# Routed experts in 128-slot blocks, sorted by expert, on three weight lanes

### Which function is being tuned?

```python
logits = xf @ gate_w.T                                   # xf: layer norm of x, 2048 x 1024 per core
_, topk_idx = jax.lax.top_k(logits + expert_bias, 2)     # 2 of 16 experts per token
topk_w = take_along_axis(sigmoid(logits), topk_idx, -1)
topk_w = topk_w / (topk_w.sum(-1, keepdims=True) + 1e-10)
gatew = (one_hot(topk_idx, 16) * topk_w[..., None]).sum(1)
for e in range(16):                                      # w1, w3: 512 x 1024; w2: 1024 x 512
    h = silu(xf @ w1[e].T + b1[e]) * (xf @ w3[e].T + b3[e])
    y = y + gatew[:, e:e + 1] * (h @ w2[e].T + b2[e])
hs = silu(xf @ sw1.T + sb1) * (xf @ sw3.T + sb3)         # shared expert, hidden width 1024
y = y + hs @ sw2.T + sb2
out = x + y
```

### What was edited?

The routed stage becomes 47 blocks of 128 slots. Slots are numbered by expert, each expert beginning at a multiple of 128, and block b belongs to the expert whose range covers it. Three lanes walk blocks 0 to 15, 16 to 31 and 32 to 46 in turn, each with its own weight buffers. Every block issues an indirect gather of its expert's weights into its lane; where the expert is the one already in the lane (or the block is past the last used one), the index is out of bounds and nothing moves. The slot table is built on chip by 32 matrix products of one-hot rows. The zero writes, the table in DRAM and the store and reload of the shared hidden rows are gone; b2 and the shared bias enter the last stage as one product of 17 rows.

```diff
-SB = 320
-TB = 256
-NOV = (2 * N - 1) // TB
-NBLK = NE + NOV
+LANES = 3
+LANE_BLOCKS = 16
+NBLK = (2 * N - NE) // 128 + NE
+NX = 4
+NY = 3
+def block_of(s):
+    return s % LANES * LANE_BLOCKS + s // LANES
...
+    W13 = [warena[:, 8192:16384], fmA[:, 0:8192], warena[:, 0:8192]]
+    W2 = [warena[:, 16384:20480], fmA[:, 8192:12288], fmA[:, 12288:16384]]
...
# GpSimd
-        for c in range(2 * NTT):
-            e.indirect_dma_start(out=slot_dr, out_offset=bass.IndirectOffsetOnAxis(ap=slots_i[:, c:c + 1], axis=0),
-                                 in_=rc["tok"][:, c:c + 1], in_offset=None).then_inc(landed("slots"), 16)
...
+        def gather_hidden(s):
+            b, lane = block_of(s), s % LANES
+            e.indirect_dma_start(out=W13[lane], out_offset=None, in_=W["w13"],
+                                 in_offset=bass.IndirectOffsetOnAxis(ap=widx[:, b:b + 1], axis=0),
+                                 bounds_check=lim, oob_is_err=False).then_inc(landed(f"w13_{lane}"), 16)
...
+        for s in range(NBLK):
+            if s + 5 < NBLK:
+                e.wait_ge(*pe.of("btr", s + 1))
+                gather_x(s + 5)
+            if s + LANES < NBLK:
+                e.wait_ge(*pe.of("bh", s, 1))
+                gather_hidden(s + LANES)
+            if 1 <= s and s - 1 + LANES < NBLK:
+                e.wait_ge(*pe.of("by", s - 1))
+                gather_output(s - 1 + LANES)
...
# SyncE
-        for x in range(NE):
-            e.dma_start(out=y_dr[384 * x + SB: 384 * (x + 1), :], in_=zero_d.partition_broadcast(384 - SB)
-                        ).then_inc(landed("yzero"), 16)
-        for i in range(NOV):
-            at = OVER + i * TB
-            e.dma_start(out=y_dr[at: at + TB, :], in_=zero_d.partition_broadcast(TB)).then_inc(landed("yzero"), 16)
...
-        for half in range(2):
-            e.dma_start(out=fmB[:, half * 8192:(half + 1) * 8192], in_=hs_dr[half]).then_inc(landed(f"hsr{half}"), 16)
...
# TensorE
+                    if j == 18:
+                        e.wait_ge(*dve.of("hots"))
+                        for c in range(2 * NTT):
+                            m = e.matmul(psF[:, 0:96], slot_hot[:, c, :], block_hot[:, c, :],
+                                         start=c == 0, stop=c == 2 * NTT - 1)
...
+        def block_hidden(s, w):
+            w13, bank = W13[s % LANES], hidden_bank(s, w)
+            if w == 0:
+                e.wait_ge(landed(f"w13_{s % LANES}"), 16 * (s // LANES + 1))
...
+            for fc in range(4):
+                m = group(bank[:, fc * 128:(fc + 1) * 128],
+                          [(w13[:, w * 4096 + dc * 512 + fc * 128: w * 4096 + dc * 512 + (fc + 1) * 128],
+                            xT[s % 2][:, dc * 128:(dc + 1) * 128]) for dc in range(NDC)])
...
+        for s in range(NBLK + 1):
+            if s < NBLK:
+                block_hidden(s, 0)
+                if s + 1 < NBLK:
+                    block_transpose(s + 1)
+                else:
+                    turn_gates(0)
+                block_hidden(s, 1)
...
+            if s >= 1:
+                block_out(s - 1)
...
# VectorE
+            e.tensor_tensor(exsame, excol, exprev, ALU.is_equal).then_inc(*dve.tick("exsame"))
+            e.tensor_scalar(exrow, excol, 128.0, rc["p"], ALU.mult, ALU.add).then_inc(*dve.tick("exrow"))
...
+            e.scalar_tensor_tensor(widx, exsame, MISS, exrow, ALU.mult, ALU.add).then_inc(*dve.tick("widx"))
```

More of the change, by code:

```diff
@@ L57 @@
 }
-SB = 320
-TB = 256
-NOV = (2 * N - 1) // TB
-NBLK = NE + NOV
[L68 to L72, removed]
+LANES = 3
+LANE_BLOCKS = 16
+NBLK = (2 * N - NE) // 128 + NE
+NSLOT = NBLK * 128
+NX = 4
+NY = 3
+MISS = 8192.0
+def block_of(s):
+    return s % LANES * LANE_BLOCKS + s // LANES
+assert sorted(block_of(s) for s in range(NBLK)) == list(range(NBLK))
 ROUTE_ROW = [
     ("rev", [16.0 - x for x in range(NE)]),
[L77 to L80, removed]
+    ("thr", [128.0 * j for j in range(16)]),
+    ("jj", [float(j) for j in range(48)]),
     ("one", [1.0] * NE),
-    ("slot0", [float(128 * t) for t in range(NTILE)]),
     ("keep", [0.0 if t == 0 else 1.0 for x in range(NE) for t in range(NTT)]),
+    ("tile", [float(t) for c in range(2) for t in range(NTT)]),
+    ("iota", [float(p) for p in range(128)]),
+    ("again", [0.0 if j % LANE_BLOCKS == 0 else 1.0 for j in range(48)]),
 ]
@@ L203, in program @@
[L203 to L207, removed]
+    gidx = keepi[:, k0 + 32:k0 + 80]
+    widx = keepi[:, k0 + 80:k0 + 80 + NBLK]
+    bo1 = keepf[:, k0 + 128:k0 + 128 + 4 * NBLK]
+    bo3 = keepf[:, k0 + 320:k0 + 320 + 4 * NBLK]
+    onehot = keepf[0:16, k0 + 512:k0 + 512 + NBLK]
@@ L208, in program @@
+    assert k0 + 560 <= 1280
     b1nat = s1a[0:16, 0:512]
     b3nat = s1c[0:16, 0:512]
[L210 to L218, removed]
@@ L219, in program @@
-    W13o, W2o = fmB[:, 0:8192], fmB[:, 8192:12288]
-    SW2 = warena[:, 8192:16384]
+    slot_hot = hbuf[:, 0:4096].rearrange("p (c q) -> p c q", q=128)
+    block_hot = warena[:, 16384:16384 + 32 * 96].rearrange("p (c q) -> p c q", q=96)
+    xg = [stage[0][:, :], stage[1][:, :], s1c[:, :].bitcast(BF16), s1a[:, :].bitcast(BF16)]
+    ybuf = [hbuf[:, 0:2048].bitcast(F32), pPT[:, :].bitcast(F32), scr8[:, 1024:2048]]
+    xT = [hbuf[:, 2048:3072], hbuf[:, 3072:4096]]
+    hT = [hbuf[:, 4096:4608], hbuf[:, 4608:5120]]
@@ L225, in program @@
-    gatewT = scr8[:, 1024:2048].bitcast(BF16)
+    ssil = [hbuf[:, 4096:5120].bitcast(F32), pPT[:, 0:1024].bitcast(F32)]
+    gateT = [xg[3], xg[0]]
+    b2all = xg[1]
     brow0 = pPT[0:1, 0:1024]
-    fmA_3d = fmA[:, :].rearrange("p (c t) -> p c t", t=N)
+    lnT_3d = [fmA[:, c * 4096:(c + 1) * 4096].rearrange("p (d t) -> p d t", t=512) for c in range(4)]
     P = nc.alloc_psum_tensor
@@ L253, in lnT, with hidden_bank, y_stored @@
     def lnT(dc, c0, c1):
-        return fmA[:, dc * N + c0: dc * N + c1]
+        at = c0 // 512 * 4096 + dc * 512 + c0 % 512
+        return fmA[:, at: at + c1 - c0]
     def hbanks(k):
         return (psA, psB) if k == 0 else (psD, psH)
[L259 to L296, removed]
+    def hidden_bank(s, w):
+        return (psA, psB, psG)[(2 * s + w) % 3]
+    def y_stored(s):
+        return landed(f"yst{s % NY}"), 16 * (s // NY + 1)
     def ybanks(ts):
@@ L466, in gather_hidden @@
[L466 to L484, removed]
@@ L486, in gpsimd_program, with gather_x @@
-        e.wait_ge(landed("yzero"), 16 * (NE + NOV))
-        e.wait_ge(*pe.of("sh3", 0, 3, 3))
-        cast_hidden(0)
-        e.wait_ge(*pe.of("slT"))
+        lim = e.to_reg(N - 1)
+        assert NE * 128 == N
+        def gather_x(s):
+            b = block_of(s)
+            e.indirect_dma_start(out=xg[s % NX], out_offset=None, in_=ln2_dr,
+                                 in_offset=bass.IndirectOffsetOnAxis(ap=gidx[:, b:b + 1], axis=0),
+                                 bounds_check=lim, oob_is_err=False).then_inc(landed(f"xg{s % NX}"), 16)
@@ new lines, in gather_hidden, with gather_output @@
+        def gather_hidden(s):
[3 more added lines that the diff above has]
+                                 bounds_check=lim, oob_is_err=False).then_inc(landed(f"w13_{lane}"), 16)
+        def gather_output(s):
+            b, lane = block_of(s), s % LANES
+            e.indirect_dma_start(out=W2[lane], out_offset=None, in_=W["w2"],
+                                 in_offset=bass.IndirectOffsetOnAxis(ap=widx[:, b:b + 1], axis=0),
+                                 bounds_check=lim, oob_is_err=False).then_inc(landed(f"w2_{lane}"), 16)
@@ L490, in gpsimd_program @@
         for i in range(7):
             e.wait_ge(landed(f"ln2s{i}"), LN2_STORES[i])
-        for i in range(3):
-            e.memset(xg[0][i], 0.0).then_inc(*pool.tick("xz0", i))
-        e.memset(xg[1][0], 0.0).then_inc(*pool.tick("xz1", 0))
+        e.memset(xg[0], 0.0).then_inc(*pool.tick("xz", 0))
+        e.memset(xg[1], 0.0).then_inc(*pool.tick("xz", 1))
         e.wait_ge(*dve.of("gidx"))
@@ L510, in gpsimd_program @@
+        e.wait_ge(*pe.of("sh3", 0, 3, 3))
         gather_hidden(0)
         gather_output(0)
-        e.wait_ge(*pe.of("btr2", 0))
+        e.wait_ge(*pe.of("bsel"))
+        e.memset(xg[2], 0.0).then_inc(*pool.tick("xz", 2))
+        e.memset(xg[3], 0.0).then_inc(*pool.tick("xz", 3))
+        e.wait_ge(*pool.last())
         gather_x(2)
[L514 to L517, removed]
-            if b % 2 == 0 and b + 3 < NBLK:
-                e.wait_ge(*pe.of("btr", b + 1))
-                gather_x(b + 3)
-            if b >= 1:
-                scatter_y(b - 1, 1)
-            if b % 2 and b + 3 < NBLK:
-                e.wait_ge(*pe.of("btr2", b + 1))
-                gather_x(b + 3)
-            if b % 2 and x + 1 < NOV:
-                e.wait_ge(*pe.of("bh", b))
-                gather_hidden(x + 1)
-            if b % 2 == 0 and x + 2 < NE and x + 2 not in PRECAST:
-                e.wait_ge(*pe.of("bh", b))
-                cast_hidden(x + 2)
-            if b == NBLK - 3:
```

(226 more changed lines are left out.)

241 lines of the change are left out of this document (58 added, 183 removed).

### What does the profiler show before the change?

How to read it: one execution, slowest core, us unless ns; L and a number is a source line. 1 busy time by engine, 2 the same in 40 slices (tenths; PEclk the granted TensorE clock), 3 DMA queues, 4 the chain that set the end, 5 groups by cost and what they waited for, 6 DMA issues and landing times.

```text
span 1077.1 us, 15518 instructions; the slowest of 8 cores (1020.9 to 1077.1 us)
## 1 busy us (share of the span) xinstructions
PE 886.9 (82%) x5509; PEld 484.5 (45%) x5509; DVE 436.3 (41%) x751; ACT 281.4 (26%) x470; POOL 246.7 (23%) x254
## 2 busy tenths in 40 slices
PE   0648999968999729957988889998898998893997
PEld 0323333334544304435655556565565665551332
DVE  4755534464547202212422333333333333332687
ACT  1564233534332101122322222222222222220000
POOL 0000000000000640272323233233233323213351
PEclk9868999988999959988988999999999999996999
DMA  8999999998553006088767885777787677857797
GB/s 265 178 140 105 104 107 98 99 109 152 100 101 76 4 6 152 21 176 185 121 135 160 187 179 113 149 150 163 175 186 153 118 143 161 172 129 281 252 324 284
DMA packets 45572, 159.16 MB, mean 148 GB/s; under 512 B 17321, under 2 KB 17655, under 8 KB 40251
## 3 DMA queue, kind: packets, MB, share of 16 engines
q0 software_dynamic: 25424, 86.10, 42.6%
q1 hardware_dynamic: 15403, 57.40, 27.2%
q10 hardware_dynamic: 4672, 14.68, 3.8%
HBM read 285.53 MB, written 73.46 MB: 333 GB/s over the span
## 4 chain that ended last, share of the span: by engine, by line
PE 50%; DMA 32%; issue 6%; DVE 4%; another core or an unknown queue 4%; POOL 3%; ACT 1%; SPq 0%; DVEq 0%; ACTq 0%; POOLq 0%
DMA fmB<-w,hbuf 24%; PE psB L647 5%; PE psA L647 5%; PE psC L659 4%; PE psD L660 4%; DMA warena<-woT 4%; PE psF L659 4%; PE psH L660 3%; PE psG L647 3%; DMA xres<-x_in 3%; PE psD L647 2%; PE psH L647 2%; PE psF L795 2%; PE psC L835 2%
## 5 line engine op out<-in xcount | busy, mean ns | idle before, releaser
L481 POOL DMA_INDIRECT y_dr<-warena,hbuf x30 | 30.5, 1017 | 164.6 <-DVE warena L1525 152.6
L437 POOL DMA_DIRECT2D warena<-sw x2 | 1.1, 527 | 270.7 <-PE psE L666 270.7
L1524 DVE COPY warena<-psC 128x512 f32<-128x512 f32 (+1 forms) x39 | 26.9, 690 | 85.5 <-PE psD L660 85.5
L1524 DVE COPY warena<-psF 128x512 f32<-128x512 f32 (+1 forms) x39 | 26.9, 690 | 82.9 <-PE psH L660 82.9
L462 POOL DMA_INDIRECT stage<-ln_dr,hbuf x32 | 32.2, 1007 | 118.7 <-PE psE L666 113.2
L666 PE MATMUL psE<-idbf,stage 128*128 128x128 bf16 x368 | 30.6, 231 | 33.1 <-DVE stage L1232 31.9
L647 PE MATMUL psG<-fmB 128*128 128x256 bf16 x320 | 42.3, 276 | 14.6 <-DMA fmB<-w,hbuf 14.6
L1162 ACT COPY hbuf<-psE 128x1024 bf16<-128x1024 bf16 (+1 forms) x48 | 41.7, 870 | 42.2 <-PE psE L666 42.2
L659 PE MATMUL psC<-fmB 128*128 128x512 bf16 x60 | 27.5, 458 | 25.5 <-DMA fmB<-w,hbuf 25.5
L560 POOL DMA_INDIRECT fmA<-y_dr,hbuf x32 | 36.8, 1151 | 50.7 <-DVE xres L1559 38.1
L659 PE MATMUL psF<-fmB 128*128 128x512 bf16 x60 | 27.6, 460 | 23.9 <-DMA fmB<-w,hbuf 23.9
(11 more groups left out here) (408 smaller groups left out, 2089.6 us busy)
## 6 DMA issues: line engine op xcount, KB each, us to landing
warena<-w POOLq DMA_DIRECT2D x8, 2048.0 KB
fmA<-w POOLq DMA_DIRECT2D x8, 2048.0 KB
y_dr<-warena SPq DMA_DIRECT2D x32, 512.0 KB, 9.0
y_dr<-c_zero SPq DMA_DIRECT2D x15, 1024.0 KB, 72.3
warena<-w POOLq DMA_DIRECT2D x8, 1024.0 KB
fmA<-w POOLq DMA_DIRECT2D x8, 1024.0 KB, 13.2
out<-xres ACTq DMA_DIRECT2D x16, 512.0 KB
warena<-sw POOLq DMA_DIRECT2D x3, 2048.0 KB, 17.3
```

The lines of the kernel that those rows point to most:

```text
L481: e.indirect_dma_start(out=y_dr, out_offset=bass.IndirectOffsetOnAxis(ap=sidx[0:n, c:c + 1], axis=0), in_=ybuf[r][0:n, :], in_offset=None, ...
L1524: e.tensor_copy(ybuf[u % 4][0:n, 0:512], pc[0:n, :]).then_inc(*dve.tick("yev0", b, i))
```

### What were the times without the change?

| | |
|---|---|
| time, median of 3 runs | 1072.18 us (1071.81 to 1075.56) |
| profiled execution, span of its slowest core | 1077.1 us |
| spans of the 8 cores in it | 1020.9 to 1077.1 us |
| TensorE matmul busy | 886.9 us (82%) |
| TensorE weight load busy | 484.5 us (45%) |
| VectorE, ScalarE, GpSimd busy | 436.3, 281.4, 246.7 us |
| chain that ended last, by engine | PE 50%, DMA 32%, issue 6%, DVE 4% |
| DMA moved | 159.16 MB |

### What happened to the run time?

New time over old: 0.8837, so faster.

| | before | after |
|---|---|---|
| time, median of 4 runs each | 1073.31 us | 951.2 us (948.76 to 953.44) |
| profiled execution, span of its slowest core | 1077.1 us (core 7) | 951.6 us (core 2) |
| first routed product | 490 us | 414 us |
| first routed product to the end of the last one | 484 us | 450 us |
| from there to the end | 103 us | 88 us |

The ratio is 0.8837, 95% interval 0.8779 to 0.8896: 122 us faster. The three lower rows are from the two profiled executions. Of their 125.5 us, 76 us lie ahead of the routed stage, only 34 us in it and 15 us behind it.

What follows compares the result with a forecast made beforehand. The prediction took DMA weight loads, 370 us against 340 us of TensorE work and incompletely overlapped, to bound the routed stage. It summed 425 us before, 395 us in and 75 us behind it to 895 us, forecasting 890 us, 825 to 960.

Steps and rivals of the forecast that it cites:

- the new limit: Routed stage: DMA weight loads, 370 us, set its length rather than tensor work, 340 us.
- 425 us before the routed stage: Ahead of the routed blocks: the stage starts near 425 us instead of 490.
- 395 us in it: Routed blocks: 370 us of loads that overlap incompletely with the block work, about 395 us.
- TensorE: 7.2 us per block, 340 us in all: Routed stage: 72 products of 0.076 us and 8 of 0.22 us per block, 47 blocks take 340 us.
- DMA: 23 us of all engines for one load with the rows and stores beside it; 370 us in all: Routed stage: about 18 loads take 415 us, less some 45 us for three landing during the shared expert.
- Incomplete overlap: 25 us: Routed stage: lanes reload only after their last block and skipped gathers queue behind real ones, so 370 us becomes about 395.
- The stop in the slot scatter and the 30 us behind the shared expert go: Before the routed stage: the 29.87 us scatter stop and 30 us before the first routed product both go.
- Zero writes delayed the woT load by perhaps 10 us: Before the routed stage: without zero writes the 42.01 us load shrinks by perhaps 10 us.
- Last stage: 100 us shrink to 75 us: Behind the routed stage: 100 us shrink by the 17.14 us reload and 32 products of 0.22 us, to 75 us.
- The way to slower that the forecast named: Routed stage: 47 blocks each wait out a gather, 14.5 us unoverlapped, 680 us; time 1,180 us; slower had chance 0.04.

### Why was the prediction nearly right, and where it was too fast?

The forecast was 890 us (825 to 960); measured 951 us. The direction, the new limit and the range held, the range near its upper end. But the sum in its terms, 425 us before the routed stage, 395 us in it and 75 us behind it, 895 us in all, came out as 414 + 450 + 88 = 952 us on the slowest core: 11 us less before the stage, 55 us more in it and 13 us more behind it.

The main cause of the measured outcome has two parts. First, the routed stage begins 76 us earlier (414 instead of 490 us): the slot table is made by products in 1.5 us instead of 32 scatters, from 354 to 393 us, beside which VectorE did nothing for 29.9 us and TensorE 6.4 us of work in that time; the 30 us between the shared expert and the first routed product are gone, as the first weights now load while the shared expert still runs (DMA share 0.93 and more from 375 us on); and the shared expert itself starts 19 us earlier. This first part is read from the two traces; no run put the scatters or the late load back alone. Second, the routed stage itself gains only 34 us (484 to 450 us) although TensorE's work in it drops from 434 to 270 us, because the weight loads, which read float32, now fill the DMA engines (share 0.87). Reading the reloads as bfloat16 instead, in a variant with evenly spaced loads, took the time from 934 to 823 us; with no reloads at all it was 803 us.

- *TensorE: 7.2 us per block, 340 us in all.* Too high as the bound it was: a block takes 5.74 us, 47 take 270 us. A hidden product costs 1.79 us/32 = 0.056 us, not 0.076 us, since the 0.076 us, taken from the transposes' busy time, had each group's drain in it: eight transposes are listed with 0.61 us, but the next product begins 0.44 us after the first of them. It did not matter, for TensorE was not the limit.
- *DMA: 23 us of all engines for one load with the rows and stores beside it; 370 us in all.* This step failed by size. The number of loads was near (about 18 forecast, 17 on the slowest core), but not their price: with loads spread evenly, the DMA share was 0.99 and one load with the rows and stores of three blocks took 27.2 us. On the slowest core loads, rows and stores took 0.87 x 432 + 1.01 x 20 = 396 us of all engines in the routed stage, 26 us more than forecast.
- *Incomplete overlap: 25 us.* This one failed by size as well: it was 450 - 396 = 54 us of idle DMA, 29 us more. The kind was right: a lane reloads only when its last block is done. With three reloads in a row and then six blocks without one the kernel took 979 us, with evenly spread ones 934 us, and the routing's own order lies between with 951 us.
- *The stop in the slot scatter and the 30 us behind the shared expert go.* Right: TensorE was busy 14.6 us of 360 to 401 us before, and after there is no such hole; the first routed product now waits 1.6 us. What held VectorE during the scatters the trace does not name ("another core or an unknown queue").
- *Zero writes delayed the woT load by perhaps 10 us.* The load shrank from 42.0 to 29.6 us. With 20 MB of zero writes put back alone it took 37.8 us, but the time was 949.6 us, so the delayed load in itself gave nothing. Whether the slower zero writes of before (72 us to land on its slowest core, 48 us in that run) made its shared expert start 19 us later, no run shows. The forecast of 425 us came near with a term whose worth is open, so its nearness is in part luck.
- *Last stage: 100 us shrink to 75 us.* It went from 103 to 88 us. The reload of the shared rows is gone, but the stage shrank by 15 us and not by 25 us. TensorE is busy 69 of the 88 us, and from 885 us on the chain passes mostly through gathers of result rows (11.9 and 9.1 us the longest) and VectorE's sums, at a DMA share of 0.86. What sets this stage was not tried; without reloads it took 93 us.

The way to slower that the forecast named, a gather waited out in each of 47 blocks, did not come: there were 15 waits for w13, 125 us in all.

In the variant with evenly spaced loads the 27.2 us from one load to the next hold 6.29 MB of float32 weights read, 3 x 0.26 MB of rows read and 3 x 0.52 MB of results written: 8.65 MB, 318 GB/s per core with all eight cores loading. The Trainium skill's page "HBM Reference", section "Specifications (TRN2)", puts the share of a core whose neighbour streams too at about 358 GB/s; the trace's 318 GB/s lies 11% below it. In the last stage of the change a trace goes above it: 377 GB/s from 905 to 945 us at a DMA share of 0.99, where nothing is cast, while other cores end their work (the first at 920.9 us). Whether HBM or the core's own DMA engines end this, no run here tells apart.

### What carries over to other kernels?

Padding that is taken out of the matmuls pays only until the loads beside them become the limit. Price a load by the bytes it reads, before the cast, with the rows and stores of the work it serves, and compare with the work between two loads: here, with even spacing, 27 us against 17 us. An order of loads that spreads them is worth the idle share of the DMA engines (44 us between the extremes), while halving the bytes is worth more (111 us on top of even spacing). A copy in bfloat16 made inside the kernel is not free, though: the cast of four of the sixteen experts kept the DMA engines busy from 60 to about 165 us (share 0.92 and more), so all sixteen would take some 400 us of them (an estimate from that run), far more than the idle time there (share 0.02 from 100 to 200 us). The variant shows what the float32 bytes cost; it is not yet a kernel to use.

### What did the runs show of the hardware?

- A cast during the DMA was priced by its source: gathers with the same rows and bytes written took all of the DMA engines with float32 (share 0.99 at 193 GB/s in the profile's count), and with bfloat16 0.88 at 297 GB/s. A load took about 20.5 us of all engines from float32 and 8.7 us from bfloat16 (estimates from these shares), and 307 GB/s of source bytes is about what float32 loads without a cast reached (313 GB/s at 0.97).
- A gather whose indices are all out of bounds costs GpSimd about 1 us of issue, and with all 44 blocks after the first three on such gathers TensorE's longest wait in the routed stage was one of 7.4 us, for the last of the three real loads.
- After waits of 4 to 14 us the next 32 hidden products took mostly 3.57 us instead of 1.79 us; from 432.3 to 435.8 us, right after such a wait, the granted clock was 0.50 (1.2 GHz), and from 443.4 to 445.0 us 1.00 (2.4 GHz). The 32 products that followed took 1.8 to 2.8 us. Mean granted clock in the routed stage: 0.84, and 0.97 without reloads. What this costs was not tried: with evenly spaced loads the slowed products stand on the chain, but the DMA engines are full anyway (0.99).
- The same zero writes of 1 MB landed in 70 to 72 us on four cores and in 48 to 50 us on the other four of one execution before, at 104 to 105 and 150 to 157 GB/s from 100 to 150 us, with a DMA share of 0.97 to 1.01 on all of them. A full share thus does not tell how fast the bytes move.
